# Typed products with ten groups loaded at once, row return and relation table in one stage, head outputs normalised bank by bank, columns loaded by fours

## What was changed

- In the two levels with an edge network, TensorE loads its column numbers four block numbers and four slots at a time, one quad ahead, instead of 16 and 16 at the head of each trip.
- The typed product loads its ten groups at once into ten places, keeps six groups of products and six product banks, has its loops unrolled, and loads the types of all tiles ahead. Preparing the relation weights moves into this stage. Before the product of the heard rows (Wa), PSUM is copied bank by bank and scattering starts with the first bank.
- The reading back by node, the turning of keys and values and the relation table form one stage; the last block stores 53 of its 128 rows.
- In the message stage ScalarE builds the one-hots of every second quad, as Relu(1 - (d - i)^2).
- The reading back of the Wa product runs inside the head stage, which mixes and centres bank by bank and scales block by block.

```diff
-table32 = dram("table32", [NP * T32, 2 * H])
+table32 = dram("table32", [N * T32, 2 * H])
...
+        def fetch(j, q):
+            r = 4 * (q % 2)
+            pe.load(first_cols[r:r + 4], blk_i[0:1, ds(j + 4 * q, 4)])
+            pe.load(slot_cols[r:r + 4], slot_i[0:1, ds(j + 4 * q, 4)])
+        def fetched_steps(q):
+            r = 4 * (q % 2)
+            return [[pe.snap(x, min_val=0, max_val=top) for x in cols[r:r + 4]]
+                    for cols, top in ((first_cols, (NB - 1) * P), (slot_cols, (RING - 1) * 2 * H))]
         def body(i, first):
-            blocks = step_blocks(pe, i * U)
-            slots = step_slots(pe, slot_cols, i * U)
+            if edges is None:
+                blocks = step_blocks(pe, i * U)
+                slots = step_slots(pe, slot_cols, i * U)
+            elif first:
+                fetch(0, 0)
...
                         edges.hidden(pe, i, u // 4, first)
+                        quad_blocks, quad_slots = fetched_steps(u // 4)
...
                 if u % 4 == 2 and edges:
+                    fetch(i * U, u // 4 + 1)
                     edges.output(pe, i, u // 4, first)
-                o, b = onehot[:, u, :], blocks[u]
+                o = onehot[:, u, :]
+                b, slot = (quad_blocks[u % 4], quad_slots[u % 4]) if edges else (blocks[u], slots[u])
...
+def by_type_phase(src, weights, sorted_y, layer=None, heard=False):
...
+                if heard and b % 4 == 0:
+                    k = b // 4
+                    pool.wait_ge((mixed if k % 2 == 0 else squared).sem, (mixed if k % 2 == 0 else squared).at(k // 2 + 1))
...
+            for g in range(GROUPS):
+                sp.dma_start(sorted_group(g).rearrange("p (c f) -> p c f", c=4),
+                             sorted_x[g * 4 * P:(g + 1) * 4 * P, :].rearrange("(c p) f -> p c f", p=P)).then_inc(group_in[g].sem, 16)
+            for g in range(GROUPS):
                 sp.wait_ge(copied.sem, copied.at(4 * g + 4))
...
+                sp.dma_start(sorted_y[g * 4 * P:(g + 1) * 4 * P, :].rearrange("(c p) f -> p c f", p=P),
+                             out_ring[:, g % 6, :, :]).then_inc(group_out[g % 6].sem, 16)
+            for r in range(6):
+                sp.wait_ge(group_out[r].sem, group_out[r].at(16 * len(range(r, GROUPS, 6))))
         @block.tensor
         def _(pe):
+            regs = (first_cols + slot_cols + sum_cols)[0:SORT_TILES]
+            for t in range(0, SORT_TILES, U):
+                part = regs[t:t + U]
+                pe.load(part, tile_type[0:1, t:t + len(part)])
+            def turn(g):
+                pe.wait_ge(group_in[g].sem, group_in[g].at(16))
+                if g >= 2:
+                    pe.wait_ge(evac.sem, evac.at(g - 1))
+                for c in range(4):
+                    mm = pe.transpose(ps[:, g % 2, c * P:(c + 1) * P], sorted_group(g)[:, c * P:(c + 1) * P], ident[:, :])
+                mm.then_inc(turned.sem, 1)
+            turn(0)
             pe.wait_ge(loaded.sem, loaded.at(16 * len(weights)))
...
+            for g in range(GROUPS):
+                if g + 1 < GROUPS:
+                    turn(g + 1)
+                pe.wait_ge(evac.sem, evac.at(g + 1))
+                for c in range(4):
+                    n = 4 * g + c
+                    t = pe.snap(regs[n], min_val=0, max_val=NT - 1)
+                    if n >= 6:
+                        pe.wait_ge(copied.sem, copied.at(n - 5))
+                    pe.matmul(ps[:, 2 + n % 6, 0:C], turned_in[:, g % 6, c, :], type_w[:, ds(t * C, C)],
+                              start=True, stop=True).then_inc(made.sem, 1)
...
+            if heard:
+                for k in range(0, BANKS, 2):
+                    a, b, _ = span(k)
+                    dve.tensor_copy(flat_src[:, a:b], accf[:, a:b]).then_inc(mixed.sem, 1)
...
+            for n in range(SORT_TILES):
+                g, c = n // 4, n % 4
+                if c == 0 and g >= 6:
+                    dve.wait_ge(group_out[g % 6].sem, group_out[g % 6].at(16))
+                dve.wait_ge(made.sem, made.at(n + 1))
+                dve.tensor_copy(out_ring[:, g % 6, c, :], ps[:, 2 + n % 6, 0:C]).then_inc(copied.sem, 1)
...
+def key_value_table_phase():
+    units = [(b, half, kv) for b in range(NB) for half in range(2) for kv in range(2)]
     with nc.Block() as block:
         @block.gpsimd
         def _(pool):
...
+            for b in range(NB):
+                pool.indirect_dma_start(kvq(b), None, sorted_kvq,
+                                        bass.IndirectOffsetOnAxis(ap=pos_i[:, b:b + 1], axis=0)).then_inc(node_in[b].sem, 16)
+            for b in range(NB):
+                pool.wait_ge(node_in[b].sem, node_in[b].at(16))
...
+                rows = LAST if b == NB - 1 else P
+                sp.wait_ge(evac.sem, evac.at(2 * m + 2))
+                sp.wait_ge(copied.sem, copied.at(2 * m + 2))
+                sp.dma_start(table32.rearrange("(n t) f -> n t f", t=T32)[b * P:b * P + rows, half * 16:(half + 1) * 16, :],
+                             rows32[0:rows, m % 3, :, :]).then_inc(ring_out[m % 3].sem, 16)
...
+            for n, (b, half, kv) in enumerate(units):
+                if n % 4 == 0:
+                    pe.wait_ge(node_in[b].sem, node_in[b].at(16))
+                if n >= 2:
+                    pe.wait_ge(evac.sem, evac.at(n - 1))
+                    pe.wait_ge(copied.sem, copied.at(n - 1))
+                if n % 4 == 0:
+                    pe.transpose(ps[:, 0, 0:P], kvq(b)[:, 0:H], ident[:, :])
+                    pe.transpose(ps[:, 1, 0:P], kvq(b)[:, H:2 * H], ident[:, :]).then_inc(turned.sem, 1)
+                    pe.wait_ge(rows_ready.sem, rows_ready.at(b + 1))
+                    pe.wait_ge(scaled.sem, scaled.at(b + 1))
+                for g in range(4):
+                    rows = slice(32 * g, 32 * g + 32)
+                    mm = pe.matmul(ps[:, 4 * kv + g, :], (value_ring if kv else key_ring)[rows, b % 2, :],
+                                   (pair_v if kv else pair_k)[rows, half * 16:(half + 1) * 16, :].rearrange("p t c -> p (t c)"),
+                                   start=True, stop=True)
...
+        @block.scalar
+        def _(act):
+            def body(i, first):
+                for q in (1, 3):
+                    if not first:
+                        act.wait_ge(quad_done.sem, quad_done.at(i * QUADS + q - 3))
+                        act.wait_ge(evac.sem, evac.at(2 * i + q // 2 - 1))
+                    for c in range(4):
+                        act.activation(apart[:, q // 2, c, :], iota_row[:, :], ACT.Square, scale=-1.0,
+                                       bias=dl_s[:, ds(i * U + 4 * q + c, 1)]).then_inc(squared.sem, 1)
+                    act.wait_ge(squared.sem, squared.at(i * HALF + 4 * (q // 2) + 4))
+                    act.activation(onehot[:, 4 * q:4 * q + 4, :], apart[:, q // 2, :, :], ACT.Relu, scale=-1.0, bias=1.0).then_inc(evac.sem, 1)
+            trips(act, body)
...
+                    if q % 2 == 0:
+                        dve.tensor_tensor(onehot[:, 4 * q:4 * q + 4, :], iota_row[:, :].unsqueeze(1).to_broadcast([P, 4, P]),
+                                          dl_s[:, ds(j, 4)].unsqueeze(2).to_broadcast([P, 4, P]), ALU.is_equal).then_inc(onehot_ready.sem, 1)
+                    dve.wait_ge(ring_in[q].sem, ring_in[q].at(16 * (i + 1)))
+                    dve.tensor_tensor(msgs[:, 4 * q:4 * q + 4, :].rearrange("p s (h o) -> p (s h) o", o=HS),
+                                      vals[:, 4 * q:4 * q + 4, :].rearrange("p s (h o) -> p (s h) o", o=HS),
+                                      score[:, ds(j, 4), :].rearrange("p s h -> p (s h)").unsqueeze(2).to_broadcast([P, 4 * HEADS, HS]),
+                                      ALU.mult).then_inc(mixed.sem, 1)
...
+                    if q % 2 == 0:
+                        pe.wait_ge(onehot_ready.sem, onehot_ready.at(i * 2 + q // 2 + 1))
+                    else:
+                        pe.wait_ge(evac.sem, evac.at(i * 2 + q // 2 + 1))
...
-    by_type_phase(Lx, [A["L3_gnn_Wk"][l], A["L3_gnn_Wv"][l], A["L3_gnn_Wq"][l]], sorted_kvq, by_node)
-    turn_keys_values_phase()
-    key_value_table_phase(l)
+    by_type_phase(Lx, [A["L3_gnn_Wk"][l], A["L3_gnn_Wv"][l], A["L3_gnn_Wq"][l]], sorted_kvq, layer=l)
+    key_value_table_phase()
     score_phase()
     softmax_phase()
     message_phase()
+    by_type_phase(Hn, [A["L3_gnn_Wa"][l]], sorted_a, heard=True)
...
+        hf_nodes = HF[:, :].rearrange("p (b f) -> p b f", f=H)
+        @block.gpsimd
+        def _(pool):
+            for b in range(NB):
+                pool.indirect_dma_start(hf_nodes[:, b, :], None, sorted_a,
+                                        bass.IndirectOffsetOnAxis(ap=pos_i[:, b:b + 1], axis=0)).then_inc(node_in[b].sem, 16)
...
+            for k in range(BANKS):
+                a, e, blocks = span(k)
+                for b in blocks:
+                    act.wait_ge(node_in[b].sem, node_in[b].at(16))
```

(210 more changed lines are left out.)

94 lines of the change are left out of this document (4 added, 90 removed).

## What the kernel has to compute

```python
def gt_layer(x, ntype, etype, src, dst, Wk, Wq, Wv, Wa, Watt, Wmsg, pri, skip, g, b):
    k = typed_linear(x, ntype, Wk)          # row n times the matrix of its node type (16 types)
    q = typed_linear(x, ntype, Wq); v = typed_linear(x, ntype, Wv)      # each seen as [n, 8 heads, 16]
    kT = jnp.einsum('nhd,htdo->nhto', k, Watt)   # 32 relations per node
    vT = jnp.einsum('nhd,htdo->nhto', v, Wmsg)
    a = jnp.einsum('ehd,ehd->eh', kT[src, :, etype], q[dst]) * pri[:, etype].T / SQRT_D
    att = edge_softmax(a, dst, n)
    hag = segment_sum(vT[src, :, etype] * att, dst)
    h = silu(typed_linear(hag, ntype, Wa))
    alpha = sigmoid(skip[ntype])[:, None]
    h = h * alpha + x * (1.0 - alpha)
    return (h - mean(h)) * rsqrt(var(h) + 1e-05) * g + b
```

## Where the time went without the edit

| what | value |
|---|---|
| median of the runs | 6284.75 us |
| profiled execution, its own time | 6284.51 us |
| its span | 6282.8 us |
| TensorE matmul busy | 3580.3 us (57%) |
| GpSimd busy (issue of indirect DMAs above all) | 3167.3 us (50%) |
| VectorE busy | 2347.1 us (37%) |
| ScalarE busy | 883.7 us (14%) |
| DMA | 773.64 MB, mean 123 GB/s |

### Profiler output for the unedited kernel

How to read it: one execution, slowest core, us unless ns; L and a number is a source line. 1 busy time by engine, 2 the same in 40 slices (tenths; PEclk the granted TensorE clock), 3 DMA queues, 4 the chain that set the end, 5 groups by cost and what they waited for, 6 DMA issues and landing times. The chain is left out here.

```text
span 6282.8 us, 75318 instructions
## 1 busy us (share of the span) xinstructions
PE 3580.3 (57%) x15913; PEld 2731.6 (43%) x15914; DVE 2347.1 (37%) x4843; ACT 883.7 (14%) x1585; POOL 3167.3 (50%) x3357
## 2 busy tenths in 40 slices
PE   3777777677757786445544246556362255555352
PEld 2777555455547774333433121344262122444251
DVE  6222332322343333111111334444692244444853
ACT  0000322322231111001000013211000033111001
POOL 1777577377727763774677310477303201777011
PEclk9555777778865557556555577665585677555675
DMA  1111344344423323222221159755352379555251
GB/s 39 53 53 52 91 116 116 81 114 118 116 78 106 105 85 112 53 52 100 70 53 52 61 191 426 245 160 161 84 169 67 118 331 372 160 160 159 66 150 32
DMA packets 600891, 773.64 MB, mean 123 GB/s; under 512 B 89655, under 2 KB 506921, under 8 KB 587985
## 3 DMA queue, kind: packets, MB, share of 16 engines
q1 hardware_dynamic: 480176, 496.35, 23.3%
q0 software_dynamic: 120608, 276.12, 16.8%
HBM read 416.10 MB, written 356.02 MB: 123 GB/s over the span
## 5 line engine op out<-in xcount | busy, mean ns | idle before, releaser
L389 POOL DMA_INDIRECT arena<-table,idx_s x3128 | 2956.7, 945 | 1985.6 <-issue 900.3
L602 PE MATMUL ps<-arena,onehot 128*128 x4160 | 1081.7, 407 | 536.7 <-POOLq L385 513.8
L602 PEld LDWEIGHTS ps<-arena,onehot 128*128 128x128 f32 x4160 | 868.2, 291 | 687.0 <-issue 687.0
L367 DVE TENSOR_TENSOR onehot<-ps,dl_s 128x512 f32<-128x512 f32 x520 | 355.9, 686 | 854.9 <-PE ps L602 814.9
L1605 PE MATMUL ps<-ident,onehot 128*128 128x128 f32 x832 | 208.5, 399 | 416.2 <-DVE onehot L367 407.6
L1616 PE MATMUL ps<-arena 128*128 x1664 | 394.0, 412 | 13.6 <-issue 13.5
L1565 DVE TENSOR_TENSOR arena<-arena,ps 128x128 f32<-128x128 f32 x832 | 183.2, 283 | 558.5 <-POOLq L385 475.6
L765 DVE SCALAR_TENSOR_TENSOR arena<-ps,vecs,arena 128x256 f32<-128x256 f32 x208 | 100.6, 484 | 750.8 <-ACT arena L744 746.8
L1616 PEld LDWEIGHTS ps<-arena 128*128 128x128 f32 x1664 | 338.2, 302 | 65.1 <-issue 64.9
L1605 PEld LDWEIGHTS ps<-ident,onehot 128*128 128x128 f32 x832 | 136.7, 200 | 473.2 <-DVE onehot L367 245.2
L1514 DVE COPY arena<-ps 128x1024 f32<-128x1024 f32 x200 | 235.8, 1220 | 250.3 <-DMA table<-arena 223.0
(11 more groups left out here) (313 smaller groups left out, 4577.1 us busy)
## 6 DMA issues: line engine op xcount, KB each, us to landing
table<-arena SPq DMA_DIRECT2D x100, 2048.0 KB
values<-arena SPq DMA_DIRECT2D x832, 64.0 KB
arena<-values SPq DMA_DIRECT2D x208, 256.0 KB
arena<-table,idx_s POOLq DMA_INDIRECT x3128
arena<-edge_times SPq DMA_DIRECT2D x208, 128.0 KB
edge_part<-arena SPq DMA_DIRECT2D x208, 128.0 KB
table<-arena SPq DMA_DIRECT2D x50, 512.0 KB
arena<-edge_part SPq DMA_DIRECT2D x98, 256.0 KB
```

What stands on the lines that cost most here:

```text
L367: is_dst = dve.tensor_tensor(onehot[:, 4 * q:4 * q + 4, :], iota.unsqueeze(1).to_broadcast([P, 4, P]), dl_s[:, ds(j, 4)].unsqueeze(2).to_b ...
L389: pool.indirect_dma_start(ring[:, ds(t % RING * 2 * H, width)], None, tab, bass.IndirectOffsetOnAxis(ap=idx_s[:, t:t + 1], axis=0)).then_i ...
L602: mm = pe.matmul(accf[:, ds(b, P)], o, ring[:, ds(slots[u], H)], start=False, stop=False, skip_group_check=True)
```

## On the chip

New time over old: 0.9607, so faster.

The changed kernel takes 6037.96 us (median of 4 runs, 6036.21 to 6039.79) against 6284.51 us for the kernel before, measured beside it. The ratio is 0.9607, 95% interval 0.9591 to 0.9624: 3.9% faster, 246.6 us. The profiled execution has a span of 6035.3 us.

A forecast was written before the change was run, and what follows sets the result against it. No one engine was taken to bound the kernel; each stage has its own chain. Minus 25, 50, 56 and 12 make 143 a layer, 286 for two; with 90 for edge levels, minus 376: 5909 us, range 5845 to 5990.

The forecast's parts named there:

- The store of 53 rows: Relation table, last block: 75 rows fewer stored would give a little, no figure of its own; within minus 50 us net.
- the way to be slower: Stalled quad loads (plus 75 us), table stage giving back all saved, ScalarE stretching message stage: 6300 us; slower had chance 0.02.
- The earlier start of the table stage: Merged table stage: first store about 10 us after the stage begins instead of 62; minus 50 us net a layer.
- Gathers and stores sharing DMA: Merged table stage: gathers share DMA with the table stores, costing some 3 us back a layer.
- Key, value and query product: First group load to first row back: 48 us instead of 73 with all groups in flight, minus 25 a layer.
- Wa product and head stage: 130 and 46 us before: groups minus 30, earlier scatter 2, gathers covering mixing minus 24; together minus 56 a layer.
- Message stage: VectorE drops one of four one-hot writes, TensorE's gap (looking like 16 column loads) stays: only minus 12 us a layer.
- Edge levels: Loads by fours let TensorE reach the gathers' pace, 489 us against 547; with the tail 45 us a level, 90 both.

## Afterwards

### Why the prediction was wrong

The prediction was 5909 us, 376 us won, with a range of 5845 to 5990; the kernel took 6037.96 us. Five stages became faster, by 370 us in all (74 in the edge levels, 59 in the key, value and query product, 105 in the earlier start of the table stage, 9 in the stages from score to message, 123 in the Wa product and the head stage), and the stretch from the first table store to the next stage became 123 us slower. The direction and the largest gains were foreseen; the step that failed was the table stage, where stores of 53 rows cost 101.5 us.

- **The store of 53 rows was counted as a small gain: wrong, and the main cause.** The prediction said that 75 rows fewer stored in the last block "give a little". The two stores of that block ran on a single DMA engine of sixteen (share 0.06, 27 GB/s), and all other work waited 63 us for them where it had waited 13, in each of two layers. With nothing changed but the last block stored as 128 rows, the changed kernel took 5936.45 us instead of 6037.96, within the predicted range. With the 53-row store put alone into the kernel before, that kernel took 6392.27 us instead of 6285.21. With 57 rows, more bytes than 53, three engines worked (share 0.19, 79 GB/s) and it took 5951.9 us. The Trainium skill, "DMA: Bandwidth & Descriptors", section "Why a DMA increments its semaphore by 16 and not by 1", states that a DMA is spread over the largest number of engines up to 16 that divides the slowest dimension of both access patterns. Here 53 gives 1, 57 gives 3 and 128 gives 16; these runs agree: the share is 0.06 and 0.19 with only the stores of 53 or 57 rows in flight, and 1.00 in the stretch of stores of 128 rows. The prediction did name a table stage that gives back all it saved as the way to be slower, but through gathers and stores sharing DMA; with 128 rows and the same gathers that wait was 13 us.
- **The earlier start of the table stage: right.** From the first row read back to the first table store I expected 10 us instead of 62; it was 9.2 and 9.4.
- **Gathers and stores sharing DMA: right in kind, too small.** I allowed 3 us without working it out; the 50 stores took 248 us from first to last issue instead of 238. DMA was already full before (share 1.00 at 426 GB/s), and the 25 gathers of 128 rows of 1536 bytes are 4.9 MB, by my estimate 11.5 us at that rate.
- **Key, value and query product: right, a little low.** 25 us a layer expected, 29 and 30 measured. With all groups in flight, 42 us pass from the first load to the first row back, where I had put 48.
- **Wa product and head stage: right.** 56 us a layer expected, 62 and 60 measured. The gathers, 32 us from first to last, run beside the bank-by-bank mixing, and from the first row back to the next layer it is 57.5 us instead of 84.
- **Message stage: direction right, size too large.** I expected 12 us a layer, since TensorE would still load its columns; about 4.6 and 3.9 came. VectorE has three operations a pair of quads instead of four, but the trip went only from 4.82 to 4.70 us. Before, VectorE was busy for all of it; now it is busy for 81 of 100 us and waits for TensorE, whose first operands are ready 1.5 us before its trip begins. So TensorE's own stream, 3.83 us of matmuls and a gap of 0.87 us, is the limit there. Loading the columns by fours in this stage lengthened that stream and made the kernel 36 us slower (6074.2 us). That the gap is the column loads is likely but was not shown.
- **Edge levels: mechanism right, size too large.** I expected 45 us a level, 90 in all; 74 came. TensorE lost its 3.0 us gap a trip and now waits for the gathers, as said (1.27 us in one place, mostly once in two quads). From a level's first gather to TensorE's last matmul it takes 502 us instead of 539, and TensorE ends 12 us after the last gather instead of 50. The 45 us were 547 us of trips against 489 us of gathers, which leaves 13 us for that tail, and the tail was right. The term that was too large is the 547 us, where the trace has 539: 21.05 us is one of the longest trips, and the trips of the two levels average 20.49 us in the kernel before.

With the last block stored as 128 rows the sum was -349 us (6285.21 to 5936.45) against -376 forecast. What is left, 27 us, is mainly the edge levels (16), the message stage (15 over two layers) and the shared DMA (14), less some 20 us that the two products and the head stage won beyond forecast. Each partial amount is read from the two traces and was not isolated by a run of its own.

### What to carry to other kernels

Cutting padding from a transfer can cost far more than it saves: look at the row count of the remainder, since storing 53 rows cost 50 us more a layer than storing 128 here. In the windows of a trace, a stretch in which no engine works and the DMA share is 1/16 or 3/16 is the sign of it. And work that was moved off a busy engine wins only up to the next stream at nearly the same pace; in the message stage VectorE's trip of 4.82 us hid TensorE's of 4.70.

### What the runs showed of the hardware that was not expected

- Stores of 16 KB a row move 27 GB/s at a DMA share of 0.06 (one DMA engine), 79 GB/s at 0.19 (three), and 421 to 426 GB/s at 1.00 (sixteen).
- A stream of TensorE with register loads in small portions was the slower one in the message stage: with matmuls of the same shape at a granted clock of 1.00 (2.4 GHz), one load of 16 numbers goes with 0.87 us a trip beyond the 3.83 us of matmuls, four loads of 4 numbers with 1.6 us. In the edge levels, where two loads of 16 stood at the head of the trip with a gap of 3.0 us, splitting them into fours came with a gain of 37 us a level. Whether the difference in the message stage is the loads themselves or how matmuls queue behind them was not separated.
